# Input chain ahead of the weights, one copy for q and k of a pair, the softmax factor moved, five head products, another order

### Which function is being tuned?

```
# layer 0, attention (pmk, pmv: the memory keys and values; 16 heads of 64)
h = rmsnorm(x, gamma); q, k, v = split(h @ w_qkv)        # windows of 64
k, v = concat([pm_k, k]), concat([pm_v, v])
attn = softmax(where(mask, q k^T * 64 ** -0.5, -inf))
x = layernorm(x + (attn v) @ w_out)
# layer 0, feed-forward
x = layernorm(x + fp4_linear(silu(fp4_linear(x, w_gate)) * fp4_linear(x, w_up), w_down))
# layer 1, attention (256 x 256 per head)
attn = softmax(q k^T * 64 ** -0.5 + bias)
x = layernorm(x + (attn v) @ o_w.T)
# layer 1, experts: y = sum_e comb[e] * down_e(silu(gate_e x) * up_e x) + shared
x = layernorm(x + y)
```

### Which lines change?

The step `rms` of the first sequence gets place 0 and `scale` and `turn0` follow, all ahead of the first `w0`, which had place 0. In layer 0 the third product of a projection waits for the low half of its weights by itself, and the first two wait for the high half alone. The buffers `qT` and `kT` become one, `qkT`, and one copy empties a bank of q and k; for layer 0 it writes windows of 64 q, 64 k and 16 memory keys. The factor 64 ** -0.5 goes into ScalarE's exponential in layer 0. In layer 1 the bias line is multiplied by 64 ** 0.5 once, and the operation that subtracts and takes the maximum has -(64 ** -0.5) in place of -1.0. Five products on zeros open the kernel in place of six. All other steps keep their work and get other places. The diff, cut to its core:

```diff
-        "rms": (1, 9),
-        "scale": (2, 11),
-        "turn0": (5, 19),
-        "w0": (0, 3, 4, 7, 13, 18, 22, 38),
-        "qk0": (14, 15, 16, 17, 32, 34, 35, 39, 43, 46, 47, 52, 72, 79, 92, 98),
-        "v0": (21, 23, 59, 62, 74, 89, 110, 135),
-        "S0": (20, 29, 42, 51, 64, 80, 108, 115),
-        "wq": (28, 31, 48, 50, 55, 58, 61, 63, 71, 85),
-        "warm": (6, 8, 10, 24, 112, 134, 149, 170),
-        "line": (30,),
-        "load1": (25, 36, 45, 76, 176, 186),
-        "loadr": (187,),
-        "loado": (242,),
...
+        "rms": (0, 8),
+        "scale": (1, 17),
+        "turn0": (2, 18),
+        "w0": (3, 4, 5, 7, 14, 19, 20, 36),
+        "qk0": (6, 9, 10, 11, 28, 29, 30, 32, 35, 46, 48, 49, 55, 83, 86, 91),
+        "v0": (22, 23, 59, 70, 71, 103, 108, 133),
+        "S0": (21, 27, 39, 47, 63, 73, 105, 114),
+        "wq": (37, 38, 41, 52, 54, 58, 60, 66, 67, 68),
+        "warm": (13, 15, 16, 109, 143, 144, 173, 175),
+        "line": (40,),
+        "load1": (24, 62, 77, 85, 96, 128),
+        "loadr": (295,),
+        "loado": (225,),
...
-WARMING = 6
+WARMING = 5
...
-        qT = sb("qT", [P, 2, PAIRS, TOKENS])
-        kT = sb("kT", [P, 2, PAIRS, SEQS * SEQ_KEYS0])
+        WIN_QK, SEQ_QK = WIN + KEYS0, SEQ + SEQ_KEYS0
+        qkT = sb("qkT", [P, 2, PAIRS, SEQS * SEQ_QK])
...
+        def w0_high(c, piece=1):
+            return w_hi_ready.after(("w0", c, piece if c in FIRST_CHUNKS else None))
+
...
-        def k_parts(kind, s, half, pair, bank):
-
-            k0, src = s * SEQ_KEYS0, bank[:, SEQ:2 * SEQ]
+        def qk_parts(kind, s, half, pair, bank):
+
+            at, src = s * SEQ_QK, bank[:, 0:2 * SEQ]
-                return kT[:, half, pair, k0:k0 + SEQ], src
-            to = kT[:, half, pair, k0:k0 + SEQ_KEYS0].rearrange("p (w k) -> p w k", k=KEYS0)[:, :, 0:WIN]
-            return to, src.rearrange("p (w k) -> p w k", k=WIN)
+                return qkT[:, half, pair, at:at + 2 * SEQ], src
+            windows = qkT[:, half, pair, at:at + SEQ_QK].rearrange("p (w k) -> p w k", k=WIN_QK)[:, :, 0:2 * WIN]
+            return windows.rearrange("p w (c k) -> p c w k", c=2), src.rearrange("p (c w k) -> p c w k", c=2, k=WIN)
-            return kT[:, half, pair, :].rearrange("p (w k) -> p w k", k=KEYS0)[:, :, WIN:KEYS0]
+            return qkT[:, half, pair, :].rearrange("p (w k) -> p w k", k=WIN_QK)[:, :, 2 * WIN:]
...
-            tok = slice(s * SEQ, (s + 1) * SEQ)
-            return qT[:, g - EXPERTS // GROUP // 2, :, tok]
+            return qkT[:, g - EXPERTS // GROUP // 2, :, s * SEQ_QK:s * SEQ_QK + SEQ]
...
-            def project(out, a, b, a_cols, b_cols):
+            def project(out, a, b, a_cols, b_cols, low_parts=None):
+                if low_parts:
+                    pe.wait_ge(*low_parts)
...
+                        low_parts = None
-                            pe.wait_ge(*w0_done(chunk_of(part, half), pair // 2))
+                            pe.wait_ge(*w0_high(chunk_of(part, half), pair // 2))
+                            low_parts = w0_done(chunk_of(part, half), pair // 2)
-                                     slice(col, col + P), slice(s * SEQ, (s + 1) * SEQ))
+                                     slice(col, col + P), slice(s * SEQ, (s + 1) * SEQ), low_parts)
...
-                                q0, k0 = t * P + w * WIN, s * SEQ_KEYS0 + (2 * a + w) * KEYS0
+                                q0 = s * SEQ_QK + (2 * a + w) * WIN_QK
+                                k0 = q0 + WIN
-                                               qT[r, half, pair, q0:q0 + WIN], kT[r, half, pair, k0:k0 + KEYS0],
+                                               qkT[r, half, pair, q0:q0 + WIN], qkT[r, half, pair, k0:k0 + KEYS0],
...
-                        q0, k0 = s * SEQ + qt * P, s * SEQ_KEYS0
+                        q0, k0 = s * SEQ_QK + qt * P, s * SEQ_QK + SEQ
-                            mm = pe.matmul(scores[:, par, qt * SEQ:(qt + 1) * SEQ], qT[r, half, pair, q0:q0 + P],
-                                           kT[r, half, pair, k0:k0 + SEQ], start=True, stop=True)
+                            mm = pe.matmul(scores[:, par, qt * SEQ:(qt + 1) * SEQ], qkT[r, half, pair, q0:q0 + P],
+                                           qkT[r, half, pair, k0:k0 + SEQ], start=True, stop=True)
...
-                    act.activation(line, bank[0:HEADS, 0:REL], ACT.Copy).then_inc(read.sem, 1)
+                    act.activation(line, bank[0:HEADS, 0:REL], ACT.Copy, scale=float(HD) ** 0.5).then_inc(read.sem, 1)
-                    act.activation(qT[:, half, pair, s * SEQ:(s + 1) * SEQ], bank[:, 0:SEQ], ACT.Copy, scale=float(HD) ** -0.5)
-                    to, src = k_parts(kind, s, half, pair, bank)
+                    to, src = qk_parts(kind, s, half, pair, bank)
...
-                    act.activation(all_heads, all_heads, ACT.Exp).then_inc(exp0_ready.sem, 1)
+                    act.activation(all_heads, all_heads, ACT.Exp, scale=float(HD) ** -0.5).then_inc(exp0_ready.sem, 1)
...
-                    dve.tensor_scalar(qT[:, half, pair, s * SEQ:(s + 1) * SEQ], bank[:, 0:SEQ], float(HD) ** -0.5, None, ALU.mult)
-                    to, src = k_parts(kind, s, half, pair, bank)
+                    to, src = qk_parts(kind, s, half, pair, bank)
...
-                                                     bias[:, half * HALF + 2 * pair + par, m0:m0 + SEQ], -1.0, 3e38, ALU.add,
+                                                     bias[:, half * HALF + 2 * pair + par, m0:m0 + SEQ], -float(HD) ** -0.5, 3e38, ALU.add,
```

More of the change, by code:

```diff
@@ L151 @@
 TIMETABLE = {
-        "rms": (1, 9),
-        "scale": (2, 11),
+        "rms": (0, 8),
+        "scale": (1, 17),
         "mem": (12, 33),
[16 rows of a table removed]
[L171 to L176, removed]
-        "warm": (6, 8, 10, 24, 112, 134, 149, 170),
-        "norm_ffn0": (167, 261),
-        "line": (30,),
-        "load1": (25, 36, 45, 76, 176, 186),
-        "loadb": (83, 93, 105, 116, 120, 128, 142, 145, 148, 171, 173, 178, 179, 196, 198, 203),
-        "loadr": (187,),
-        "loado": (242,),
[15 rows of a table removed]
[L199 to L204, removed]
[8 rows of a table removed]
[16 rows of a table added]
+        "gate": (115, 116, 201, 202),
+        "upper": (120, 121, 204, 206),
+        "qh": (122, 127, 132, 139, 142, 147, 156, 160, 161, 162, 126, 131, 138, 140, 146, 149, 159, 163, 164, 166,
+         205, 211, 215, 221, 223, 232, 234, 236, 238, 240, 210, 212, 220, 222, 230, 233, 235, 248, 250, 251),
+        "hT": (150, 154, 249, 256),
+        "down": (167, 259),
+        "warm": (13, 15, 16, 109, 143, 144, 173, 175),
+        "norm_ffn0": (170, 261),
+        "line": (40,),
+        "load1": (24, 62, 77, 85, 96, 128),
+        "loadb": (61, 90, 97, 106, 112, 118, 123, 124, 125, 155, 165, 176, 177, 179, 186, 194),
+        "loadr": (295,),
+        "loado": (225,),
[15 rows of a table added]
+        "gates": (314, 388),
+        "route": (311, 312, 315, 316, 389, 390, 391, 392),
+        "combT": (320, 403),
+        "up": (338, 339, 353, 356, 359, 363, 366, 370, 379, 382, 394, 395, 404, 407, 412, 413, 420, 423, 426, 428,
+         432, 441, 444, 448, 449, 458, 459, 462, 465, 469, 475, 480, 486, 495),
+        "mix": (348, 350, 355, 357, 360, 368, 375, 381, 385, 399, 400, 402, 408, 409, 416, 417, 422, 425, 427, 430,
[8 rows of a table added]
 }
```

### What did one profiled run look like?

How to read it: one execution, slowest core, us unless ns; L and a number is a source line. 1 busy time by engine, 2 the same in 40 slices (tenths; PEclk the granted TensorE clock), 3 DMA queues, 4 the chain that set the end, 5 groups by cost and what they waited for, 6 DMA issues and landing times.

```text
span 197.6 us, 5132 instructions; the slowest of 8 cores (196.6 to 197.6 us)
## 1 busy us (share of the span) xinstructions
PE 185.5 (94%) x1816; PEld 156.6 (79%) x1816; DVE 154.3 (78%) x477; ACT 138.2 (70%) x381; POOL 84.7 (43%) x110
## 2 busy tenths in 40 slices
PE   7799799999998989999999999999999999999991
PEld 6677698998767887677786877977677998999990
DVE  1557999979999589799997769878556788659864
ACT  3467668746785605899987689858998636665852
POOL 2175366994324532200030544733005573777940
PEclk9999999999999999999999999999999999999998
DMA  5899960041245139601263364352754000492001
GB/s 119 184 209 225 126 116 3 9 89 41 51 104 130 28 119 215 125 31 25 85 129 100 101 132 108 97 171 63 215 197 113 9 0 2 80 293 57 3 0 55
DMA packets 13497, 19.55 MB, mean 99 GB/s; under 512 B 1792, under 2 KB 10656, under 8 KB 13472
## 3 DMA queue, kind: packets, MB, share of 16 engines
q1 hardware_dynamic: 13472, 19.23, 40.5%
HBM read 18.37 MB, written 0.85 MB: 97 GB/s over the span
## 4 chain that ended last, share of the span: by engine, by line
PE 63%; DVE 18%; SPq 6%; ACT 4%; issue 3%; DMA 3%; POOL 0%; DVEq 0%; ACTq 0%
PE outs L865 7%; PE scores L822 7%; PE turned L838 6%; PE shared L765 6%; PE shared L632 4%; PE shared L633 3%; PE shared L634 3%; DMA ffn_wq<-in_w_down 3%; PE outs L749 2%; PE turned L933 2%; PE turned L932 2%; PE turned L934 2%; SPq L541 2%; PE outs L632 2%; PE outs L633 2%
## 5 line engine op out<-in xcount | busy, mean ns | idle before, releaser
L1048 ACT ACTIVATE e<-e,neg_max 128x256 f32<-128x256 f32 x64 | 31.6, 498 | 3.0 <-DVE neg_max L1193 3.0
L1430 POOL TENSOR_TENSOR h_lo<-pT,h_hi 128x256 fp32r<-128x256 f32 x31 | 22.5, 743 | 10.2 <-ACT h_hi L1098 9.9
L1193 DVE CUSTOM_DVE_ANT_0 e<-scores,bias 128x256 f32<-128x256 f32 x64 | 23.3, 420 | 3.6 <-PE scores L822 3.4
L632 PE MATMUL shared<-xT_hi,w_hi 128*128 128x256 f32 x64 | 20.2, 316 | 1.0 <-DVE xT_lo L1154 0.7
L1393 POOL TENSOR_TENSOR w_lo<-raw,w_hi 128x512 fp32r<-128x512 f32 x6 | 8.6, 1431 | 27.6 <-ACT w_hi L967 27.6
L822 PE MATMUL scores<-kT,qT 64*128 64x256 f32 x128 | 18.1, 401 | 0.6 <-DVE neg_max L1193 0.6
L633 PE MATMUL shared<-xT_lo,w_hi 128*128 128x256 f32 x64 | 18.0, 282 | 0.0
L634 PE MATMUL shared<-xT_hi,w_lo 128*128 128x256 f32 x64 | 18.0, 281 | 0.0
L1400 POOL TENSOR_TENSOR e<-e,inv_sum 128x320 f32<-128x320 f32 x16 | 13.4, 857 | 8.5 <-DVE inv_sum L1182 8.4
L838 PE MATMUL turned<-ident_x,e 128*128 128x128 f32 x128 | 16.8, 274 | 0.0
L1405 POOL TENSOR_TENSOR w_lo<-raw,w_hi 128x384 fp32r<-128x384 f32 x8 | 7.9, 1008 | 19.4 <-ACT w_hi L978 19.4
(11 more groups left out here) (224 smaller groups left out, 560.6 us busy)
## 6 DMA issues: line engine op xcount, KB each, us to landing
bias<-line_scratch SPq DMA_DIRECT2D x16, 192.0 KB, 3.9
raw<-in_w_qkv SPq DMA_DIRECT2D x10, 256.0 KB, 5.5
spread<-inverse_scratch SPq DMA_DIRECT2D x8, 256.0 KB, 3.9
v<-comb_scratch SPq DMA_DIRECT2D x4, 512.0 KB, 6.8
qT<-comb_scratch SPq DMA_DIRECT2D x4, 512.0 KB, 9.8
raw<-in_experts SPq DMA_DIRECT2D x3, 576.0 KB, 5.1
raw<-in_experts SPq DMA_DIRECT2D x2, 768.0 KB, 4.9
w_out<-in_w_out SPq DMA_DIRECT2D x2, 512.0 KB, 5.0
```

The lines of the kernel that those rows point to most:

```text
L632: pe.matmul(out, a_hi[:, a_cols], b_hi[:, b_cols], start=True, stop=False)
L1048: ins = act.activation(part, part, ACT.Exp, bias=neg_max[:, b, c:c + 1], scale=-1.0, accum_out=sums1[:, s, half, of:of + 1])
L1193: dve.tensor_tensor_reduce(e[:, b, c * SEQ:(c + 1) * SEQ], scores[:, par, qt * SEQ:(qt + 1) * SEQ], bias[:, half * HALF + 2 * pair + par, ...
L1430: pool.tensor_tensor(h_lo[:, g % RING, :], h[:, g % 3 * SEQ:(g % 3 + 1) * SEQ], h_hi[:, g % RING, :].bitcast(F32), ALU.subtract).then_inc( ...
```

### How fast was the old version?

| | before |
|---|---|
| median of 3 runs | 200.1 us (200.07 to 200.38) |
| the profiled execution, its own time | 199.46 us |
| its span on the slowest core | 197.6 us (cores: 196.6 to 197.6) |
| TensorE matmul busy | 185.5 us, 94% |
| VectorE / ScalarE / GpSimd busy | 78% / 70% / 43% |
| granted TensorE clock, by core | 0.994 to 1.000 |
| matmul busy in 0 to 10, 10 to 20, 20 to 30, 30 to 40 us | 7.61, 9.51, 8.68, 10.00 us |
| matmul busy in 40 to 60, 60 to 80, 80 to 100 us | 19.45, 18.00, 19.81 us |
| matmul busy in 100 to 120, 120 to 140, 140 to 197 us | 20.00, 19.57, 52.90 us |

### Did it help?

Change in run time: +0.58%.

The changed kernel is slower: its median is 201.96 us (200.79 to 202.66) against 200.91 us for the kernel before in the same comparison, a ratio of 1.0058 with a 95% interval of 1.0032 to 1.0084. Run again beside the last experiment, it came to 1.0101 (1.0080 to 1.0123). Executions in which several cores showed a clearly lower clock all along and took about 10% longer are left out of all ratios.

A forecast was written before the change was run, and what follows sets the result against it. The prediction took TensorE to bound the kernel, its matmuls busy for 94% of the span. Its terms, start, shorter waits and new waits, summed as 200.1 - 0.8 - 1.2 + 0.6 = 198.7 us, range 197.0 to 200.6.

The forecast's parts named there:

- The start itself: Input sent ahead of the weights: first projection near 7.3 us, 1.6 earlier, of which 0.8 us was counted as lasting.
- the waits of layer 0: TensorE's waits of 1.7 us at layer 0's scores and 1.1 at a feed-forward transpose shrink: 1.2 us gained.
- The waits elsewhere: New waits that the new order makes in other places: 0.6 us lost.
- The moved factor costs nothing: Moving the factor 64 ** -0.5 was taken to cost nothing; no time counted.
- the single copy: One copy per pair: some 2 us of ScalarE and VectorE freed, nearly all beside a busy TensorE; small.
- The strongest way to the other side: New order makes VectorE or a load late for TensorE in later layers, some 2.5 us: about 201; chance of slower 0.18.

The follow-up runs named there:

- the last experiment: Changed kernel plus three warming steps ahead of the first weights, order of before from place 337 on, and twelve idle VectorE instructions: 199.16 us, ratio 0.9960 to the kernel before.

### Why was the prediction wrong?

I forecast 198.7 us, 0.7% faster, on two gains, a start 0.8 us ahead and shorter waits in layer 0. The kernel came out 0.6% slower (ratio 1.0058, interval 1.0032 to 1.0084), 1.0% in a second comparison.

- **The main cause is TensorE's clock at the start**, a term that the sum didn't have. The new order moved three warming steps (twelve matmuls on the identity that nothing reads) from between the input's transposes and the first projection to behind the projections. TensorE idled there for 1.24 us, and then did the first projections at half the rate on four of eight cores in one profile and five in another (products 0.21 us apart in place of 0.12). On five of these nine the granted clock shows it, with 3.4 us at 0.50; on the other four only the spacing does, and their transposes ahead of the idle stretch were slow already (0.63 to 0.66 us in place of 0.43), so there TensorE hadn't fallen back but not yet come up. The time is that of the slowest core: in the second profile 199.7 to 200.0 us on the cores that were hit, 197.9 to 198.0 on the others. The cleanest test is a kernel with the changed start and the order of before in the expert stage. With the three warming steps put back ahead of the projections, and nothing else changed, it went from 200.83 to 199.42 us; nine of ten executions had a core with a mean granted clock of 0.991 or less without them, none of nine with them. The changed kernel with only these steps put back came to a ratio of 1.0037, and all eight cores lay within 197.2 to 198.0 us. I had the move of `warm` before me in the diff and counted the earlier first projection as a gain only.
- **The start itself** I put 1.6 us earlier at the first projection, of which 0.8 would last. It came 0.9 us earlier on core 0 (8.41 to 7.48 us), and 0.35 us of that was left at the first scores of layer 0. Together with the waits of layer 0, counted at 1.2, the kernel was 1.5 us ahead at 75 us (75.00 to 73.46). So the direction was right, and for the two terms of 0.8 and 1.2 us 1.5 us were measured.
- **The waits elsewhere** I put at 0.6 us; this term was mis-sized. The new order gave back about 1.0 us between 75 and 151 us. No wait above 0.4 us stands in that stretch, and why TensorE was busy 0.8 us longer on the same products wasn't tested. It cost another 1.0 us between 151 and 164 us: four more multiplications for the experts stand ahead of VectorE's scaling of the attention output, which starts 0.94 us later (154.03 to 154.97 us), and the last projection, norm and gates hang on it. With the order of before put back from there on, and the warming steps as well, the stretch behind layer 1's attention took 39.6 us in place of 40.6, and the kernel was faster than before, at a ratio of 0.9969 (0.9948 to 0.9990).
- **"The moved factor costs nothing"**, and the single copy is small: the copies took 0.60 us (ScalarE) and 0.68 (VectorE) in place of pairs of some 0.66 and 0.75, as forecast. But with twelve multiplications taken out of VectorE's program, 0.67 us were lost on every core in a place where none of them stood. In the second sequence's routing chain 0.35 us pass between two instructions where nothing is to be waited for, and the chain, late by that, finds GpSimd in the middle of a product and ends only with it. The changed code with the whole order of before shows it as well (ratio 1.0014, interval 0.9996 to 1.0031). Twelve idle instructions at the head of VectorE's program took the first stall away and made the wait for GpSimd longer (0.74 us in place of 0.51), so the time didn't move.
- **The strongest way to the other side**, that the new order makes VectorE late for TensorE in the layers behind, by 2.5 us, is shown for 1.0 us, between 151 and 164 us. The other 1.0 us, from 75 to 151 us, was lost in the same layers but not in waits for VectorE. I gave this rival too little weight, and it wasn't the largest part: the order of the expert stage put back gave 1.0 us, the warming steps 1.4.

On a core that did its first projections at the full rate the account is -1.5 (start and layer 0), +1.0 (75 to 151 us), +1.0 (151 to 164 us) and +0.7 (the routing chain): 1.2 us, where 1.16 were measured at the last transposes. A core that was hit adds 1.8. The kernel's own loss is less than the sum of these (1.05 us in the first comparison, 1.75 in the second), as the slowest core of the kernel before varies too: from 197.2 to 199.5 us over its executions on one chip, where the core in this account took 196.8.

The traces agree with the Trainium skill, TensorE: Matmul & The Clock Gate, Part 1 ("The HAM clock gate"): the clock is gated by how busy the array has been lately, and where it changes differs from run to run. Here the same 1.24 us idle stretch came with slow projections on some cores and not on others. They agree also with the Trainium skill, SBUF — State Buffer, "SBUF: two separate sides": VectorE with two operands in SBUF and GpSimd share a pair of ports, and the one that starts first keeps it for its whole instruction. The product that was 0.09 us ahead took 0.19 us, the one that was 0.02 us behind took 0.74.

What stays open: what stalls VectorE at that place in its instruction stream. The Trainium skill says in Runtime: NRT & Kernel Launch, "Instruction fetch mechanics", that an engine's program comes in block by block and that crossing a block costs little and is mostly hidden. The 0.35 us that twelve instructions moved away would fit a crossing that isn't hidden. The DMA view has one packet of instructions (8 KB, queue 14) near this chain, and it moves with the stall: on core 0 it starts at 166.6 us with the change, 0.7 us behind the late second load, but 1.3 us ahead of that load in the kernel before and 1.0 us ahead of it with the padding. The view doesn't say whose instructions these are, and other paddings weren't tried, so the crossing is likely and not shown.

### What carries over to other kernels?

When a change moves work forward, look at what stood in the gap. Here matmuls that nobody reads, between a transpose and the first products, kept the clock up, and leaving them out of an idle stretch of 1.24 us cost 1.4 us of the kernel's time. On eight cores what happens to some of them sets the time of all, so read the clock and the spacing of matmuls core by core, not the mean. And read a new order against the old one by starts of the same work: here that showed in one table which stretch gained and which gave it back.

### What did the runs show of the hardware?

- The same program with the same idle stretch did its first projections at the full rate on four cores of eight and slowly on four, in another profile on five. Matmuls of 256 columns (float32r) then stood 0.21 us apart in place of 0.12. On five of these nine cores the granted clock fell from 1.00 to 0.50 for 3.4 us; on the other four the transposes ahead of the stretch were slow already (0.63 to 0.66 us in place of 0.43), and the view still shows a granted clock of 1.00. So the spacing of the matmuls has to be read beside the clock.
- Slow transposes alone do no harm when TensorE stays busy behind them. With the warming steps in the gap and the old order of the expert stage five cores took 0.63 us for the transposes and 1.51 to 2.11 us for the twelve warming matmuls (1.50 at the full rate), and all did their projections at the full rate. With the changed code in the old order one core had an idle 1.16 us ahead of its transposes, took 0.66 us for them and 2.77 us for the warming matmuls, and was slow up to the third product of the projections.
- The dropped product on zeros doesn't cost the clock by itself: with five of them and warming steps in the gap no core's mean granted clock fell under 0.994 in 37 executions of four kernels.
- A stall of 0.35 us in VectorE went away when its instruction stream grew by twelve instructions, some 160 us earlier.
- A VectorE product of 128x32 with two operands in SBUF took 0.19, 0.51 or 0.74 us, by whether it started 0.09 us ahead of GpSimd's product of some 0.72 us, 0.26 behind or 0.02 behind its start.
